# VectorE order, load order and PSUM layout at the seam between attention and feed-forward

### What does this kernel compute?

```python
def attn(x):                                  # key, value: 4096 x 1024
    g = gelu(x @ key.T)
    w = g / l2norm(g) * sqrt(4096)
    return w @ value

def ffn(x):                                   # Wr, Wk, Wv: 1024 x 1024
    prev = shift_one_row_down(x)              # zero row ahead of each sequence
    xr = mu_r * x + (1 - mu_r) * prev
    xk = mu_k * x + (1 - mu_k) * prev
    return sigmoid(xr @ Wr) * (square(relu(xk @ Wk)) @ Wv)

x = x + layernorm(attn(layernorm(x)))
x = x + layernorm(ffn(layernorm(x)))
```

### What was edited?

All of it acts from the last attention chunk to the first feed-forward chunk.

- VectorE, last attention chunk: `l2_rows` moves ahead of `differences(0)`; the 16 `mix(0, m)` were four after each of w = 0 to 3 and are now 4, 6 and 6 at w = 1, 2, 3, behind `attn_stats` of the same w.
- VectorE, first feed-forward chunk: `ln2_stats` of the last tile moves ahead of `differences(1)`; 5 mixes stand ahead of the first gate and 4, 4, 3 behind the gates (9 and 2, 2, 3 before).
- GpSimd's queue: the loads of Wr and Wv wait until the first `lnT` load has landed.
- PSUM: `ps_r` (banks 2 and 3 before) and the first `ps_v` (banks 4 and 5) change places.
- TensorE and ScalarE: the last tile's transpose and its copy out, with the wait for that copy, move from ahead of the first r group to behind it, ahead of the first v group.

```diff
--- before.py
+++ after.py
@@ -183,8 +183,10 @@
             zb = [sb(bctx, f"zb{i}", [128, D], F32) for i in range(2)]
             x1b = [sb(bctx, f"x1b{i}", [128, D], F32) for i in range(4)]
             ps_k = [ps(bctx, f"ps_k{i}", [128, 512], F32) for i in range(2)]
+
+            ps_v = [ps(bctx, "ps_v0", [128, 1024], F32)]
             ps_r = ps(bctx, "ps_r", [128, 1024], F32)
-            ps_v = [ps(bctx, f"ps_v{i}", [128, 1024], F32) for i in range(2)]
+            ps_v.append(ps(bctx, "ps_v1", [128, 1024], F32))
 
         def sp_program():
             sp.dma_start(out=xa[0], in_=xin[0:128, :]).then_inc(s_xa[0], 16)
@@ -319,6 +321,8 @@
                 residual(n)
             pool.wait_ge(p_s, NSB * NCH)
             for name, dram, dst in (("k", wkT, Wk_sb), ("r", wrT, Wr_sb), ("v", wvT, Wv_sb)):
+                if name == "r":
+                    pool.wait_ge(s_lnT[0], 16)
                 for h in range(2):
                     pool.dma_start(out=dst[:, h * 4096:(h + 1) * 4096],
                                    in_=dram[h * 128:(h + 1) * 128, :]).then_inc(s_w[name][h], 16)
@@ -440,11 +444,8 @@
                                       xkT[c % 2][:, ci, :], start=(ci == 0), stop=(ci == 7))
                     i.then_inc(p_k, 1)
                 if c == 0:
-                    transpose("ln2", NCH - 1, NT[-1] - 1)
                     for h in range(2):
                         pe.wait_ge(s_w["r"][h], 16)
-                    pe.wait_ge(s_evt, len(tr_no))
-                    pe.wait_ge(s_l2, NCH)
                     pe.wait_ge(s_yat, NTALL)
                 pe.wait_ge(s_mix, 16 * c + 16)
                 for t in range(4):
@@ -459,8 +460,11 @@
                                           start=(ci == 0), stop=(ci == 7))
                     i.then_inc(p_r, 1)
                     if u == 0:
+                        transpose("ln2", NCH - 1, NT[-1] - 1)
                         for h in range(2):
                             pe.wait_ge(s_w["v"][h], 16)
+                        pe.wait_ge(s_evt, len(tr_no))
+                        pe.wait_ge(s_l2, NCH)
                     if u >= 2:
                         pe.wait_ge(s_y, u - 1)
                     for di in range(8):
@@ -591,9 +595,10 @@
                 act.activation(out=kaT[:, 7, :], in_=rl[1], func=AF.Square).then_inc(s_ka, 1)
                 if c == 0:
                     ln2_rows(NCH - 1, NT[-1] - 1)
-                    ln2_out(NCH - 1, NT[-1] - 1)
                 for t in range(4):
                     u = 4 * c + t
+                    if u == 0:
+                        ln2_out(NCH - 1, NT[-1] - 1)
                     act.wait_ge(p_r, u + 1)
                     if u >= 2:
                         act.wait_ge(s_y, u - 1)
@@ -790,33 +795,32 @@
                         attn_stats(c, w - 1)
                     for i in ln1_during(c, w):
                         ln1_stats(c + 1, i)
+                    if w == 0:
+                        l2_rows(c)
                     if c == NCH - 1 and w == 0:
                         differences(0)
-                    if c == NCH - 1:
-                        for m in range(4 * w, 4 * w + 4):
+                    if c == NCH - 1 and w >= 1:
+                        for m in range((0, 4, 10)[w - 1], (4, 10, 16)[w - 1]):
                             mix(0, m)
                     if w >= 1:
                         ln2_stats(c, w - 1)
-                    if w == 0:
-                        l2_rows(c)
             for c in range(BCH):
                 if c == 0:
                     attn_stats(NCH - 1, NT[-1] - 1)
                 else:
                     gate(4 * c - 1)
                 more = c + 1 < BCH
+                if c == 0:
+                    ln2_stats(NCH - 1, NT[-1] - 1)
                 if more:
                     differences(c + 1)
-                    for m in range(2 if c == 0 else 9):
-                        mix(c + 1, m)
-                if c == 0:
-                    ln2_stats(NCH - 1, NT[-1] - 1)
-                    for m in range(2, 9):
+                    for m in range(5 if c == 0 else 9):
                         mix(c + 1, m)
                 for t in range(3):
                     gate(4 * c + t)
                     if more:
-                        for m in range((9, 11, 13)[t], (11, 13, 16)[t]):
+                        for m in range((5, 9, 13)[t] if c == 0 else (9, 11, 13)[t],
+                                       (9, 13, 16)[t] if c == 0 else (11, 13, 16)[t]):
                             mix(c + 1, m)
             gate(31)
```

### Where does the old version spend its time?

One profiled execution on the slowest core, in us unless ns is written; L12 is line 12 of the kernel. 1 busy time (PEld: TensorE's weight loads), 2 busy tenths in 40 slices (PEclk: granted clock), 3 DMA queues, 4 the chain that ended last, 5 costly groups with the idle time before them and its releaser, 6 DMA issues.

```text
span 1365.9 us, 21364 instructions; the slowest of 8 cores (1351.5 to 1365.9 us)
## 1 busy us (share of the span) xinstructions
PE 1273.5 (93%) x6546; PEld 616.9 (45%) x6546; DVE 922.0 (67%) x2231; ACT 482.6 (35%) x646; POOL 170.5 (12%) x94
## 2 busy tenths in 40 slices
PE   0699999999999999999999999998397999999996
PEld 0344464564555644444444444444143444444442
DVE  2476587487685876865875776681576778777744
ACT  1332343242433424423423433340042444344442
POOL 2000100100101001001001001100021222222222
PEclk9999999999999999999999999999698999999998
DMA  9996311301303113013112303208442342333231
GB/s 177 197 173 132 107 49 47 108 24 47 109 24 101 47 63 108 9 62 109 47 32 92 87 8 101 78 8 161 86 155 93 124 155 108 124 125 127 105 124 62
DMA packets 68640, 126.19 MB, mean 92 GB/s; under 512 B 36784, under 2 KB 44976, under 8 KB 65712
## 3 DMA queue, kind: packets, MB, share of 16 engines
q1 hardware_dynamic: 65360, 101.75, 23.7%
q0 software_dynamic: 3168, 23.07, 10.1%
HBM read 105.93 MB, written 41.94 MB: 108 GB/s over the span
## 4 chain that ended last, share of the span: by engine, by line
PE 90%; DMA 6%; DVE 2%; issue 1%; ACT 0%; POOL 0%; another core or an unknown queue 0%; DVEq 0%; ACTq 0%; SPq 0%; POOLq 0%
PE ps_s L370 33%; PE ps_o L420 32%; PE ps_r L456 8%; PE ps_v L470 8%; PE ps_k L438 7%; DMA lnT<-lnTd 4%; DMA xa<-xin 2%; PE ps_t L346 2%; DVE xkT L746 1%; DVE diff L728 1%; DVE st L641 0%; DVE st L640 0%; POOL x1b L330 0%; ACT ln1T L493 0%
## 5 line engine op out<-in xcount | busy, mean ns | idle before, releaser
L420 PE MATMUL ps_o<-V_sb,gT 128*128 128x512 bf16 x2112 | 470.0, 381 | 28.8 <-ACT yb L505 26.6
L370 PE MATMUL ps_s<-ln1T,K_sb 128*128 128x512 bf16 (+2 forms) x2304 | 449.0, 357 | 1.4 <-ACT ln1T L493 1.4
L420 PEld LDWEIGHTS ps_o<-V_sb,gT 128*128 128x128 bf16 x2112 | 205.0, 98 | 268.4 <-issue 34.7
L370 PEld LDWEIGHTS ps_s<-ln1T,K_sb 128*128 128x128 bf16 x2304 | 225.2, 98 | 217.9 <-issue 4.4
L540 ACT ACTIVATE gT<-ps_s 128x512 bf16<-128x512 f32 (+2 forms) x288 | 158.4, 550 | 273.3 <-PE ps_s L370 273.1
L689 DVE TENSOR_TENSOR tmp<-gT 128x512 f32<-128x512 bf16 (+2 forms) x279 | 187.0, 671 | 63.0 <-ACT gT L540 45.3
L315 POOL TENSOR_TENSOR yb<-yb,xr 128x1024 f32<-128x1024 f32 x33 | 78.7, 2384 | 884.7 <-ACT yb L505 884.7
L697 DVE TENSOR_TENSOR acc<-acc,tmp 128x512 f32<-128x512 f32 (+2 forms) x279 | 174.6, 626 | 0.9
L456 PE MATMUL ps_r<-Wr_sb,xrT 128*128 128x512 bf16 x512 | 118.2, 385 | 1.6 <-DVE xkT L746 1.6
L470 PE MATMUL ps_v<-Wv_sb,kaT 128*128 128x512 bf16 x512 | 115.7, 379 | 0.0
L438 PE MATMUL ps_k<-xkT,Wk_sb 128*128 128x512 bf16 x512 | 112.1, 379 | 0.8 <-ACT rl L578 0.8
(11 more groups left out here) (74 smaller groups left out, 754.7 us busy)
## 6 DMA issues: line engine op xcount, KB each, us to landing
xa<-xin SPq DMA_DIRECT2D x32, 512.0 KB, 5.0
xr<-xin SPq DMA_DIRECT2D x32, 512.0 KB, 4.6
x1s<-yb SPq DMA_DIRECT2D x32, 512.0 KB, 3.7
x1b<-x1s SPq DMA_DIRECT2D x32, 512.0 KB, 3.6
out<-x1b SPq DMA_DIRECT2D x32, 512.0 KB, 2.7
K_sb<-kT POOLq DMA_DIRECT2D x8, 1024.0 KB, 37.6
V_sb<-vv POOLq DMA_DIRECT2D x8, 1024.0 KB, 88.9
lnTd<-ln2T SPq DMA_DIRECT2D x32, 256.0 KB, 4.7
```

What stands on the lines that cost most here:

```text
L370: i = pe.matmul(ps_s[use % 3][:, 0:COLS[c]], K_sb[:, o + d * 512:o + d * 512 + 128], ln1T[:, d * 512:d * 512 + COLS[c]], start=(d == 0), s ...
L420: i_ = pe.matmul(ps_o[n % 2][:, h * 512:(h + 1) * 512], gT[:, s * 512 + o:s * 512 + o + 128], V_sb[:, s * D + h * 512:s * D + (h + 1) * 51 ...
```

### How fast was the old version?

| what | value |
|---|---|
| time, median of 3 runs | 1359.29 us (1359.04 to 1366.77) |
| the profiled execution's own time | 1366.99 us |
| its span (core 2, the slowest) | 1365.9 us |
| spans of the 8 cores | 1351.5 to 1365.9 us |
| PE / DVE / ACT / POOL busy | 1273.5 / 922.0 / 482.6 / 170.5 us |
| chain that ended last, by engine | PE 90%, DMA 6%, DVE 2% |

### Faster or slower?

Faster: a run takes 1.1% less time than it did.

The changed kernel takes 1348.17 us (median of 5 runs, 1346.47 to 1350.29). The kernel before took 1359.04 to 1369.03 us beside it; a fifth, disturbed run at 1530.27 us is left out, and so are such runs from all that follows. The ratio is 0.9887, 95% interval [0.9847, 0.9928]: 1.1% faster. The forecast was 1333 us, 1324 to 1346. The direction was right and the size was not: 1348.17 us lies 2 us above the range.

What follows compares the result with a forecast made beforehand. TensorE was taken to bound the kernel: 26.6 + 2.4 + 5.6 + 2.5 - 5 = 32 us off the slowest core's 1366.99 us gives 1335 us. Allowing for a usual run of 1359 us, it said 1333 us, 1324 to 1346.

Steps and rivals of the forecast that it cites:

- first gap: TensorE's 26.57 us wait at tile 2's attention product for tile 0's scaled rows; all or nearly all of 26.6 us goes.
- low clock behind it: Slow matmuls after the first gap, 18 in 6.29 us where 16 take 3.62; about 2.4 us goes.
- second gap: Ahead of the first r group: 5.29 and 1.62 us go, about 1.3 comes in; 5.6 net plus 2.5 us low clock.
- new waits in the first k stage: Waits of TensorE's transposes and the first relu for late ln2 statistics, put at 5 us with full clock.
- VectorE's tightness: In the last tiles VectorE becomes the tight engine: two more mixes, 0.69 us each, come ahead of ln2 statistics.
- lnT's landing: With Wr and Wv held back, the load takes 42.5 x 3/7, 18 us, landing near 943 instead of 967.
- usual run: The kernel before usually takes 1359 us, presumably with a shorter lnT wait, so gains less; hence 1333 us.

### Why was the prediction right in direction and wrong in size?

The kernel took 1348.17 us, where it took 1359.04 to 1369.03 us before and 1333 us was forecast. The main cause of the gain is that the 1 MB load of lnT, the first rows of the feed-forward layer, no longer shares the DMA engines with the weights Wr and Wv. With the two lines that hold back Wr and Wv alone the kernel took 0.9899 [0.9833, 0.9964] of the time before; with everything but those lines 0.9970 [0.9937, 1.0004]; with all of it 0.9887. The forecast named the right thing to win: the first gap, in which TensorE waits for row statistics that queue on VectorE behind work that needs lnT.

The terms of the forecast, set beside what core 2, the slowest of the profile before, shows in the two profiles:

| term | forecast, us | measured on core 2, us |
|---|---|---|
| first gap | -26.6 | -23.1 (26.57 to 3.44) |
| low clock behind it (the rest of the way to the first k group) | -2.4 | -0.4 |
| second gap, ahead of the first r group, with its low clock | -8.1 | -8.3 |
| new waits in the first k stage | +5 | +4.2 (15.4 to 19.5) |
| second k stage | not in the sum | +6.9 (13.8 to 20.7) |
| sum | -32 | -20.8 |

- **Right: the second gap and VectorE's tightness.** The transposes' new place and the r bank's new place, which no run tells apart, took 8.3 us off, 8.1 forecast; with the load wait alone the two waits of this gap stayed, at 5.26 and 1.62 us on the slowest core. The wait for the first relu, which the forecast foresaw because two more mixes stand ahead of the last statistics, came at 4.2 us with its low clock (with the load wait alone the wait was at most 0.8 us).
- **Mis-sized: lnT's landing.** The step that failed first is the estimate that lnT lands after 42.5 x 3/7, or 18 us, so that the first gap closes: the load's time was scaled by the bytes under way. lnT took 20.5 to 24.1 us on the cores, so 1.7 to 5.3 us of the first gap stayed, and on six of the eight cores the low clock stayed behind it. The time does not go by bytes. Beside all three weights (6 MB) lnT took 28.5 to 42.5 us, beside Wk alone (2 MB) 20.5 to 24.1 us, and alone 6.0 to 8.0 us. Beside Wk alone it ended with Wk: 0.3 to 0.5 us after Wk's second half landed, on every core. With Wk held back too, the first gap was gone on all cores and the way from the last attention chunk's products to the second feed-forward chunk's first r group 8 to 9 us shorter.
- **What the time goes by: packets in turn.** The traces count the packets. In the ten us from 11 to 21 us behind the issue of lnT, the eight cores of the kernel before moved 206 to 241 packets of lnT beside 207 to 229 of the weights, on core 2 214 beside 213; but lnT's were 0.22 MB there and the weights' 1.54 MB. The Trainium skill, in "DMA: Bandwidth & Descriptors", section "Queues, rings and completion order", says that each DMA engine takes the queues it has work for in turn, a packet at a time; these counts agree. So lnT, in 1 KB packets, got one part in eight of the bytes for as long as a weight in 7 KB packets was under way.
- **Left out: the second chunk.** The forecast ended at the first v group. The change moved four more mixes of the next chunk behind the first three gates (the VectorE step that multiplies a tile's v by its gate), 4, 4 and 3 in place of 2, 2 and 3, so the gates came 10.0 us apart while TensorE made a tile in 6.9 us. The third gate's statistics came late, ScalarE does that tile's scaling ahead of the next relu, and on the slowest core TensorE waited 3.75 us for that relu, with 1.9 us of slow matmuls behind it. With the mixes spread as before, nothing else altered, that k stage was 13.8 us on all cores, and the way from the last attention chunk's products to the second chunk's first r group 5 to 6 us shorter.
- **The base.** 32 us were taken from 1366.99 us, a run in which one core's lnT took 42.5 us, and two more because the usual run of the kernel before was thought to be 1359 us. There is no one usual run: beside the changed kernel the kernel before took 1359.04, 1359.29, 1366.77 and 1369.03 us. Beside the experiments it took 12 times of 16 1370.99 to 1379.36 us, with the slowest core 4.8 to 15.0 us behind the next, and four times 1363.27 to 1365.10 us, with 0.4 to 1.7 us between the two; in no run with the load wait was it more than 4.1 us. So a part of the gain is that such a late core no longer comes, and a forecast from its 26.57 us gap is too large for the runs without one: the other seven cores of that profile had first gaps of 12.6 to 20.8 us. That the late core of the untraced runs was late by its lnT is likely but not shown.

The sum was off by 11.2 us: 5.5 for lnT, 6.9 for the second chunk, less 1.0 in the other terms, but for rounding. With the 1.6 us by which core 2 reached the last chunk later in the profile after, and the two taken off for the usual run, this makes up nearly all of the 15 us between forecast and result.

With both terms mended (Wk waits too, the mixes spread as before) the kernel took 1339.77 us on a chip where the whole change took 1353.52 us. What stays open is why lnT lands after 28.5 to 36.7 us on seven cores and 42.5 us on one in the same execution of the kernel before. It hangs on a few packets: of lnT's 1040, core 2 moved all but 17 in the first 30 us.

### What carries over to other kernels?

Ask of a late load what it shares the DMA engines with, and take the price of the sharing from a row of the same pair of queues, not from bytes: a 1 MB load that lands in 6 to 8 us alone took three times as long beside one 2 MB load on another queue. When competing loads are made to wait, look at the one that is still let through; here the one weight that was not held back cost 8 to 9 us. Where two queues share the engines, count packets: the load in small ones loses most. Before a forecast is taken from the slowest core, see how the other cores and other runs stand: the largest gap of one core is not what every run can win. When work moves behind a step that returns with every tile, set that step's new period against the bottleneck's (10.0 against 6.9 us) and follow the delay into the next chunk, through the program order of the engine between the two.

### What did the hardware show that was not expected?

- A mix on VectorE takes 0.69 us (three took 2.07 us at 1044.21 us on core 6 of the changed kernel), but 2.84 us when GpSimd's 2.72 us addition started 0.44 us ahead of it (1025.36 and 1025.80 us on the same core); four mixes beside one such addition took 4.83 us. The Trainium skill, in "Trainium Architecture — The Big Picture", section "What this means for kernel authors", says that VectorE and GpSimd contend for a pair of ports and that "it's an exclusive lock (not a bandwidth split)". The trace agrees: the mix is 2.15 us longer than alone, nearly the 2.28 us that GpSimd's instruction still had to run.
- Short gaps cost more than their length. Behind the 5.25 us gap that stayed on core 6, 32 matmuls took 8.42 us instead of 7.07, at a mean granted clock of 0.87 from 960 to 969 us, a mix of the two levels 1.2 and 2.4 GHz; behind the 3.43 us wait 16 took 5.01 instead of 3.6 us, at 0.79 from 994 to 1002 us. On two cores, with first gaps of 1.73 and 2.81 us, the 32 matmuls took 7.07 us, while gaps of 2.23 and 2.55 us on two others cost as much as longer ones (8.75 us): not every gap has this price.
